# Expert scores as eight more columns of the output projection

## What was changed

The host now gives W_out unturned. On the chip a matrix `center` (identity less 1/128) is built, the gate weights are multiplied by it and become its last 8 columns, and W_out is multiplied by these 136 columns. The projection then gives the centered input to the norm in 128 columns and, in 8 more, the scores before they are divided by the standard deviation; `scale_scores` does that. The score matmuls go, x1h of both halves comes ahead of the copies x1T, and x1l no longer waits for x1T. The fillers ahead of y are spread anew: 2, 2, 1, 7, 10 in place of 6, 7, 10.

```diff
+            def fold_gate():
+                pe.wait_ge(center_built, 1)
+                pe.wait_ge(wout_loaded, 16)
+                pe.wait_ge(z_silu_done, 2)
+                pe.matmul(ps_fold_gate, center[:, 0:P], wgate, start=True, stop=True).then_inc(folded, 1)
+
+            def fold_out():
+                pe.wait_ge(fold_copied, 1)
+                for t in range(2):
+                    last = pe.matmul(ps_fold[:, t], wout_rows[:, t * P:(t + 1) * P], center[:],
+                                     start=(t == 0), stop=(t == 1))
+                last.then_inc(folded, 1)
...
+            def project_input():
+
+                for c in range(NCH):
+                    pe.matmul(ps_out[c // 2][:, c % 2], x_own[:, c * P:(c + 1) * P], center[:],
+                              start=(c % 2 == 0), stop=False)
+
             def project_skip():
-
-                pe.wait_ge(ident_built, 1)
-                for c in range(NCH):
-                    pe.matmul(ps_out[c // 2][:, c % 2 * P:(c % 2 + 1) * P], x_own[:, c * P:(c + 1) * P],
-                              ident[:], start=(c % 2 == 0), stop=False)
-                pe.wait_ge(wout_loaded, 16)
+                pe.wait_ge(fold_copied, 2)
                 pe.wait_ge(skip_ready, 2)
...
-            def score_experts(i):
-                pe.wait_ge(x1_copied, i + 1)
-                for c in (2 * i, 2 * i + 1):
-                    last = pe.matmul(ps_scores[:, c * NE:(c + 1) * NE], x1T[:, c * P:(c + 1) * P], wgate,
-                                     start=True, stop=True)
-                last.then_inc(scores_ready, 1)
...
             project_steps()
+            fold_gate()
+            keep_warm(psC, 2)
+            fold_out()
+            project_input()
+            keep_warm(psC, 2)
             project_skip()
-            keep_warm(psC, 6)
+            keep_warm(psC, 1)
             pe.wait_ge(dt_done, 3)
             keep_warm(psC, 7)
...
             first_expert_high(0)
-            score_experts(0)
             first_expert_low(0)
-            score_experts(1)
             first_expert_high(1)
...
+            high_x1(0)
+            high_x1(1)
             copy_x1(0)
             copy_x1(1)
...
             def low_x1(i):
                 at = slice(i * HALF, (i + 1) * HALF)
                 dve.wait_ge(x1_high, i + 1)
-                dve.wait_ge(x1_copied, i + 1)
...
+            def scale_scores(i):
+
+                dve.wait_ge(x1_rstd_ready, i + 1)
+                at = slice(2 * i, 2 * i + 2)
+                dve.tensor_tensor(lg[:, at], ps_out[i][:, :, P:DS], rstd[:, at].unsqueeze(2).broadcast_to([P, 2, NE]),
+                                  ALU.mult).then_inc(scores_scaled, 1)
...
             weigh_dt(AF)
+            copy_fold_gate()
             weigh_dt(C)
             weigh_dt(AO)
+            copy_fold()
             weigh_decay(C)
...
             norm_x1(1)
+            scale_scores(0)
+            scale_scores(1)
             low_x1(0)
```

More of the change, by code:

```diff
@@ L46, in build @@
     CR = P // 2
+    DS = P + NE
     LEAD_1, NSMALL = lead_1.shape[1], 2 * 7 + 2 * NX + 1
@@ L73, in build @@
         wout_gate = sb("wout_gate", [P, 2 * P + NE])
-        wout, wgate = wout_gate[:, 0:2 * P].rearrange("p (t d) -> p t d", t=2), wout_gate[:, 2 * P:]
+        wout_rows, wgate = wout_gate[:, 0:2 * P], wout_gate[:, 2 * P:]
+        center, wout = sb("center", [P, DS]), sb("wout", [P, 2, DS])
         small_sb = lead[:, 0:NSMALL]
@@ L135, in build @@
         ps_halo = psDC[:, 0:4]
-        ps_out, ps_turn = (psA[:, 0:HALF], psZA[:, 0:HALF]), (psC[:, 0:HALF], psZC[:, 0:HALF])
-        ps_scores, ps_weights = psA[:, 0:NCH * NE], psDF
+        ps_out = tuple(bank[:, 0:2 * DS].rearrange("p (c n) -> p c n", c=2) for bank in (psA, psZA))
+        ps_turn = psC[:, 0:HALF], psZC[:, 0:HALF]
+        ps_fold_gate, ps_fold = psZC[:, 0:NE], psZC[:, NE:NE + 2 * DS].rearrange("p (t n) -> p t n", t=2)
+        ps_weights = psDF
         ps_sum, ps_fin = (psDC[:, 0:HALF], psC[:, 0:HALF]), (psDF[:, 0:HALF], psDO[:, 0:HALF])
@@ L152, in build @@
         cleared, constants_built, ident_built = sem("cleared"), sem("constants_built"), sem("ident_built")
+        center_built, folded, fold_copied = sem("center_built"), sem("folded"), sem("fold_copied")
         idle_cleared, gaps_cleared, pick_built = sem("idle_cleared"), sem("gaps_cleared"), sem("pick_built")
@@ L173, in build @@
             "x1_ready", "x1_turned", "x1_high", "x1_copied", "x1_low"))
-        scores_ready, scores_copied, shifted_ready, exps_ready, routing_steps = (sem(n) for n in (
-            "scores_ready", "scores_copied", "shifted_ready", "exps_ready", "routing_steps"))
+        scores_scaled, shifted_ready, exps_ready, routing_steps = (sem(n) for n in (
+            "scores_scaled", "shifted_ready", "exps_ready", "routing_steps"))
         weights_split, weights_ready, weights_turned, weights_copied, weights_spread = (sem(n) for n in (
@@ L294, in project_steps @@
                 step_from(psDO, DT_AA, AO, stop=True).then_inc(dt_multiplied, 1)
+            def fold_gate():
[9 more added lines that the diff above has]
+                last.then_inc(folded, 1)
             def project_out_part(t, src, c, start, stop):
-                at = slice(c * P, (c + 1) * P)
-                return pe.matmul(ps_out[c // 2][:, c % 2 * P:(c % 2 + 1) * P], src[:, t, at], wout[:, t, :],
+                return pe.matmul(ps_out[c // 2][:, c % 2], src[:, t, c * P:(c + 1) * P], wout[:, t],
                                  start=start, stop=stop)
+            def project_input():
+                for c in range(NCH):
+                    pe.matmul(ps_out[c // 2][:, c % 2], x_own[:, c * P:(c + 1) * P], center[:],
+                              start=(c % 2 == 0), stop=False)
             def project_skip():
-                pe.wait_ge(ident_built, 1)
-                for c in range(NCH):
-                    pe.matmul(ps_out[c // 2][:, c % 2 * P:(c % 2 + 1) * P], x_own[:, c * P:(c + 1) * P],
-                              ident[:], start=(c % 2 == 0), stop=False)
-                pe.wait_ge(wout_loaded, 16)
+                pe.wait_ge(fold_copied, 2)
                 pe.wait_ge(skip_ready, 2)
@@ L321, in turn_x1 @@
             def turn_x1(i):
+                pe.wait_ge(ident_built, 1)
                 for c in (2 * i, 2 * i + 1):
@@ L367, in expert_1 @@
                 if k == 2:
-                    pe.wait_ge(scores_copied, 1)
+                    pe.wait_ge(scores_scaled, 1)
                 if k == 3:
-                    pe.wait_ge(x1_high, 2)
-                    pe.wait_ge(x1_copied, 2)
+                    pe.wait_ge(scores_scaled, 2)
                 if k == 5:
@@ L376, in expert_1 @@
                 mm3(ps_g[k], w13_h[:, k, 0], w13_l[:, k, 0], x1h[:], x1l[:]).then_inc(g_ready, 1)
+                if k == 1:
+                    pe.wait_ge(x1_copied, 2)
                 if k > 3:
@@ L492, in split_b2, with high_x1 @@
                 act.activation(b2_hl[:], b2_raw[:], ACT.Copy).then_inc(b2_high, 1)
+            def high_x1(i):
+                at = slice(i * HALF, (i + 1) * HALF)
+                act.wait_ge(x1_turned, i + 1)
+                act.activation(x1h[:, at], ps_turn[i], ACT.Copy).then_inc(x1_high, 1)
             def copy_x1(i):
                 at = slice(i * HALF, (i + 1) * HALF)
-                act.wait_ge(x1_turned, i + 1)
-                if i == 0:
-                    act.activation(x1h[:, at], ps_turn[i], ACT.Copy).then_inc(x1_high, 1)
+                act.wait_ge(x1_low, i + 1)
                 act.activation(x1T[:, at], ps_turn[i], ACT.Copy).then_inc(x1_copied, 1)
-                if i == 1:
-                    act.activation(x1h[:, at], ps_turn[i], ACT.Copy).then_inc(x1_high, 1)
             def x1_inv_std(i):
@@ L687, in x1_stats @@
                 for c in (2 * i, 2 * i + 1):
-                    last = dve.bn_stats(stats[:, c], ps_out[i][:, c % 2 * P:(c % 2 + 1) * P])
+                    last = dve.bn_stats(stats[:, c], ps_out[i][:, c % 2, 0:P])
                 last.then_inc(x1_sums_done, 1)
@@ L699, in norm_x1 @@
                 for c in (2 * i, 2 * i + 1):
-                    dve.tensor_scalar(r[:, c], ps_out[i][:, c % 2 * P:(c % 2 + 1) * P], mv[:, c, 0:1], rstd[:, c:c + 1],
+                    dve.tensor_scalar(r[:, c], ps_out[i][:, c % 2, 0:P], mv[:, c, 0:1], rstd[:, c:c + 1],
                                       ALU.subtract, ALU.mult).then_inc(x1_ready, 1)
@@ L705, in low_x1, with copy_fold_gate, copy_fold @@
                 dve.wait_ge(x1_high, i + 1)
-                dve.wait_ge(x1_copied, i + 1)
                 dve.tensor_tensor(x1l[:, at], ps_turn[i], x1h[:, at].bitcast(F32), ALU.subtract).then_inc(x1_low, 1)
             flat = lambda t: t[:].rearrange("p c e -> p (c e)")
+            def copy_fold_gate():
+                dve.wait_ge(folded, 1)
+                dve.tensor_copy(center[:, P:DS], ps_fold_gate).then_inc(fold_copied, 1)
+            def copy_fold():
```

(15 more changed lines are left out.)

## The computation

```python
x = layernorm(x + attn(x))               # attn: gated conv and scan, 192 channels; ends in y @ W_out.T
x = layernorm(x + ffn(x))

def ffn(xt):                             # 8 experts, the best 2 of each token, and one shared expert
    scores = softmax(xt @ gate_w.T)      # gate_w: 8 x 128
    top_vals, top_idx = top_k(scores, 2)
    combine = sum(one_hot(top_idx, 8) * top_vals[..., None], axis=1)
    y = sum_e combine[:, e] * ((silu(xt @ w1[e] + b1[e]) * (xt @ w3[e] + b3[e])) @ w2[e] + b2[e])
    z = (silu(xt @ sw1 + sb1) * (xt @ sw3 + sb3)) @ sw2 + sb2
    return y + z
```

## Baseline

| what | value |
|---|---|
| median of the timed executions | 60.04 us (59.88 to 65.1, 3 runs) |
| the profiled execution's own time | 59.84 us |
| its span, slowest core (core 5) | 58.1 us |
| span of the other cores | 57.0 to 58.1 us |
| mean granted TensorE clock of the cores | 0.974 to 1.000 |
| busy TensorE / VectorE / ScalarE / GpSimd | 51.8 / 40.0 / 33.2 / 23.3 us |
| share of the chain that ended last | TensorE 46%, VectorE 7% |

### Profiler output for the unedited kernel

The page is one execution under the profiler, slowest core; times in us unless marked ns, Lnnn a source line. Parts: engine busy times, 40 slices in busy tenths (PEclk is TensorE's granted clock), DMA queues, the critical chain, the costliest instruction groups (busy, mean ns, idle before and its releaser), DMA issues.

```text
span 58.1 us, 920 instructions; the slowest of 8 cores (57.0 to 58.1 us)
## 1 busy us (share of the span) xinstructions
PE 51.8 (89%) x312; PEld 41.3 (71%) x312; DVE 40.0 (69%) x100; ACT 33.2 (57%) x56; POOL 23.3 (40%) x32
## 2 busy tenths in 40 slices
PE   2999999999999999989999999999999999996000
PEld 2994364263499999879979887887879989992000
DVE  3002179996453699995955888958799789928940
ACT  4300466979999992003380697845994667930600
POOL 6896000980000699999910000000964575300000
PEclk9999999999999999999999999999999999999955
DMA  0699989970000000000000000000000000000033
GB/s 0 165 313 196 231 279 300 278 270 26 0 0 11 0 0 0 0 6 0 0 0 0 0 0 0 0 0 0 11 0 0 0 6 0 0 0 0 0 88 92
DMA packets 1988, 3.30 MB, mean 57 GB/s; under 512 B 192, under 2 KB 1216, under 8 KB 1984
## 3 DMA queue, kind: packets, MB, share of 16 engines
q1 hardware_dynamic: 1984, 3.25, 20.0%
HBM read 2.99 MB, written 0.26 MB: 56 GB/s over the span
## 4 chain that ended last, share of the span: by engine, by line
PE 46%; DVE 7%; DVEq 1%; issue 0%
PE psD L226 5%; PE psD L225 5%; PE psD L224 5%; PE psD L231 3%; PE psC L226 2%; PE psC L224 2%; PE psC L225 2%; PE psZA L298 2%; DVE o_tm L796 2%; PE psA L347 2%; PE psZC L226 2%; PE psZC L225 2%; PE psZC L224 2%; PE psZA L347 2%; DVE stats L785 2%; DVE y L674 1%
## 5 line engine op out<-in xcount | busy, mean ns | idle before, releaser
L926 POOL TENSOR_TENSOR h_l<-conv,h_h 128x512 fp32r<-128x512 f32 x2 | 2.5, 1290 | 11.3 <-ACT h_h L536 11.3
L231 PE MATMUL psD<-idle 128*128 128x128 f32 x32 | 5.7, 353 | 1.1 <-DVE idle L594 1.1
L231 PE MATMUL psC<-idle 128*128 128x128 f32 x52 | 6.1, 275 | 0.0
L231 PEld LDWEIGHTS psD<-idle 128*128 128x128 f32 x32 | 5.4, 261 | 1.1 <-DVE idle L594 1.1
L529 ACT ACTIVATE s_act<-psD,lead 128x512 f32<-128x512 f32 x8 | 5.4, 687 | 1.1 <-PE psD L226 0.5
L231 PEld LDWEIGHTS psC<-idle 128*128 128x128 f32 x52 | 6.0, 192 | 0.0
L892 POOL TENSOR_TENSOR decayed_z<-ae,sz 128x512 f32<-128x512 f32 x2 | 2.5, 1279 | 6.5 <-ACT ae L480 6.5
L461 ACT ACTIVATE conv<-psA,lead 128x512 f32<-128x512 f32 x2 | 1.5, 772 | 4.6 <-PE psA L234 4.6
L601 DVE SCALAR_TENSOR_TENSOR conv<-psA,lead,conv 128x511 f32<-128x511 f32 (+1 forms) x4 | 3.0, 748 | 1.5 <-ACT conv L461 1.5
L910 POOL TENSOR_TENSOR w_l<-w_raw,w_h 128x768 fp32r<-128x768 f32 x2 | 3.6, 1810 | 0.0
L506 ACT ACTIVATE log_var<-mv,eps 128x2 f32<-128x2 f32 x2 | 0.6, 298 | 5.3 <-DVE mv L694 5.3
(11 more groups left out here) (203 smaller groups left out, 157.7 us busy)
## 6 DMA issues: line engine op xcount, KB each, us to landing
w_raw<-w_dram SPq DMA_DIRECT2D x3, 384.0 KB, 9.4
w_raw<-w_dram SPq DMA_DIRECT2D x1, 576.0 KB, 8.9
lead<-lead_dram SPq DMA_DIRECT2D x1, 352.0 KB, 3.3
lead<-lead_dram SPq DMA_DIRECT2D x1, 288.5 KB, 3.8
out_dram<-o_tm SPq DMA_DIRECT2D x2, 128.0 KB, 1.9
wdt_sb<-w_dt_dram SPq DMA_DIRECT2D x1, 224.0 KB, 4.9
wout_gate<-w_out_gate_dram SPq DMA_DIRECT2D x1, 132.0 KB, 5.7
wz_sb<-w_z_dram SPq DMA_DIRECT2D x1, 128.0 KB, 4.0
```

Of the source, the lines that this page charges most:

```text
L231: pe.matmul(dst[:, 0:P], idle[:], idle[:], start=True, stop=True)
L926: pool.tensor_tensor(h_l[:, k], h[k], h_h[:, k].bitcast(F32), ALU.subtract).then_inc(hidden_low[k], 1)
```

## On the chip

The kernel now needs 1.5% less time.

The median fell from 59.96 us (the kernel before, with the runs beside this one) to 59.13 us (four runs, 58.93 to 59.19). The ratio is 0.985, 95% interval 0.982 to 0.987. The slowest core's span went from 58.1 to 57.2 us.

What follows compares the result with a forecast made beforehand. The prediction took TensorE to set the pace behind the first layer norm. It summed 60.04 - 0.95 (score matmuls gone) + 0.35 (later y) to about 59.4 us, leaned to 59.3, range 58.6 to 60.1.

Steps and rivals of the forecast that it cites:

- What bounds the kernel there: Behind the first layer norm, TensorE sets the pace without a real gap from 29.71 us to the last layer.
- The gain, forecast 0.95 us: Without both score matmul blocks, the first expert's twelve half-width matmuls take about 1.45 us, not 2.40: 0.95 us less.
- The forecast's 1.45 us: Time for twelve half-width matmuls without score matmuls: twice the last six's 0.79 us, less the start.
- The wait for the copies x1T: The two blocks of score matmuls, at 30.27 and 30.95 us, also wait for the copies x1T; no separate size.
- That nothing else would hold them: ScalarE's x1h of the second half comes ahead of x1T, so nothing else need hold the half-width matmuls.
- The earlier routing: Routing starts earlier by about as much as the half-width matmuls gain; no gain of its own was added.
- The give-back, forecast 0.35 us: Ahead of the norm, projections and fillers behind the second fold copy bring y's second half at 26.3 us, not 25.98.
- Leaning to 59.3: Final forecast set below the sum of about 59.4 us, since some fillers may end earlier.
- The way to slower: Waits for fold copies halve TensorE's granted clock; 6.1 us of projections and fillers double, 65 us; slower by over 2%: 0.05.

## Looking back

### Why the prediction was nearly right, and which term was mis-sized

The main cause of the gain is the TensorE time of the eight score matmuls that the change takes out of a stretch where TensorE works without a gap. Put back with idle data, and everything else of the change kept, they bring the time from 59.13 back to 59.96 us, ratio 1.000 (0.998 to 1.003) to the kernel before.

- **What bounds the kernel there.** The forecast said TensorE, from the first expert's matmuls to the last layer. That held: from the start of the last projection to the first full-width matmul each of the eight cores took about 0.86 us less, and behind it 19.95 to 19.97 us, as before.
- **The gain, forecast 0.95 us.** The twelve half-width matmuls took 1.49 us in place of 2.40, so 0.91 us. The two blocks of four records began 0.46 and 0.45 us before the weight loads that followed them, which is the same sum. The forecast's 1.45 us was near, as it came from six matmuls that already ran without score matmuls between them. The wait for the copies x1T that it named beside their time cost nothing: in the trace before the copies were done at 29.84 and 30.12 us, the two blocks began their loads at 30.14 and 30.84, and no idle time shows ahead of them.
- **That nothing else would hold them.** This needed the new order of the copies. With the scores gone and the old order kept, x1l waits for x1T, and the stretch takes 1.76 us in the trace: 0.64 of the 0.91 us come without the new order, and 0.27 need it. The order alone, with the score matmuls kept, gave no gain: 60.18 us, ratio 1.004.
- **The earlier routing.** It was counted as no gain, and by itself it is none: with it kept and the eight matmuls put back, the time was that of the kernel before. But the rest needs it. TensorE waits for VectorE's fourth product of an expert before it spreads the experts' weights, and VectorE makes that product after the routing. In the trace before, the product ended at 37.61 us and the load that waits for it began at 37.92, so TensorE could have come there at most 0.31 us earlier, not 0.88. By an estimate from these times, routing as late as before would have held it there for about 0.57 us; no run shows how much of that would have reached the end. With the order of the copies changed alone the routing came 0.56 us later, and 0.1 us was lost behind the stretch.
- **The give-back, forecast 0.35 us: the step that was mis-sized.** The forecast let TensorE's own order of wider projections and fillers reach the second half of y at 26.3 us, 0.3 us behind the data. It reached it in time: the last projection started at 25.98 us on the slowest core, as before, and what remains is 0.03 us for the eight wider columns of that half (from its start to the first expert matmul 3.76 us, against 3.73). Four small errors of one direction made the rest. The second fold copy ran right behind VectorE's last product, and the eight projections of the skip term started at 18.34, not 18.5, and took 1.92 us, not 1.95. The 18 fillers took 4.02 us, not 4.15: the 0.23 us for each came from a group's busy time of 5.30 us for 23, which holds the tail of the last one; from start to start they are 0.223 us. The four projections of the first half took 0.93 us, not 0.98. With three fillers less the last projection began at 25.97, behind a wait of 0.18 us for VectorE's product, and the time did not fall (59.19 us).
- **The sum.** 0.91 less 0.03 is 0.88 us, and the trace shows 0.88 at the first full-width matmul (32.11 to 31.23) and 0.9 at the end of the span. The forecast's own sum was 60.04 - 0.95 + 0.35, so 59.44 us, 0.31 above the measured 59.13, because the give-back was 0.32 too large; with 0.91 and 0.03 in place of 0.95 and 0.35 the sum is 59.16. Leaning to 59.3, as some fillers might end earlier, went the right way, without a size for it.
- **The way to slower** was a fall of the granted clock while TensorE waits for the fold. It did not come: the granted clock was 1.00, its upper level of 2.4 GHz, from 16 to 32 us in the trace, and TensorE was busy for 15.96 of these 16 us, as fillers and the input's projection stood in both waits for the copies.

The loads of the two blocks and of what followed them, in the trace before, and the two rows that bear on the routing:

```profile
30.14 0.54 PEld L330 LDWEIGHTS psA<-wout_gate,x1T 128*128 128x128 f32 x4
30.60 0.19 PEld L361 LDWEIGHTS psD<-x1l,w_h 128*128 128x128 f32 x1
...
30.84 0.53 PEld L330 LDWEIGHTS psA<-wout_gate,x1T 128*128 128x128 f32 x4
31.29 0.19 PEld L355 LDWEIGHTS psD<-x1h,w_h 128*128 128x128 f32 x1
...
36.87 0.74 DVE L763 SCALAR_TENSOR_TENSOR term<-psC,lead,s_act 128x512 f32<-128x512 f32 x1
...
37.92 0.19 PEld L347 LDWEIGHTS psZA<-cT,pick_r 128*128 128x128 f32 x1
```

A score matmul did not cost its few columns but what a wide matmul costs; the load of its weights is the likely reason, which no run isolates. One of 8 columns shows as two records of 8 columns, each with its own load of 128 columns, and a block of two such matmuls took 0.46 us, 0.115 us a record. That is what a 256-column record of the experts takes from start to start (0.11 to 0.12 us). The Trainium skill, in "TensorE: Matmul & The Clock Gate", section "LDWEIGHTS (loading the stationary operand)", gives the time of a load in ns as the columns of the stationary operand over 1.2. By that, an estimate, four loads of 128 columns take 0.43 us, and the trace's 0.46 is near it.

As eight more columns of a matmul whose weights are loaded anyway, a projection pays far less for them: the eight projections of the skip term took 1.92 us from 18.34 to 20.26, against 1.79 us (16.75 to 18.54) with 128 columns, 0.016 us a matmul. But all 20 projections are wider, and the fold is new: by an estimate 0.32 us for the columns, and 0.14 and 0.47 us for the fold's two groups of records (15.84 to 15.98 and 16.50 to 16.97), 0.93 us in all. That is as much TensorE time as the 0.91 us taken out. The gain is not less work but its place: nearly all of it now lies where TensorE would otherwise run fillers until VectorE's products come.

### What to carry to other kernels

A matmul of 8 columns that loads full weights took here as long as one of 256, while a few extra columns of a matmul that is there already were cheap. Folding them in had its own price, so the change paid because it moved the work out of the stretch that paces the end, to where the engine has time to spare. Price such a change by the start-to-start distance in the stretch that paces the end, not by busy time: here the busy time of TensorE fell by 0.6 us and the span by 0.9. When a forecast adds up an engine's queue against the arrival of its data, compare the two ends; the later one counts. Where fillers stand in the queue, as here, the chain of waits did not tell which one it was; taking three of them out did.

### What the runs showed that was not expected

The new order of the copies is worth 0.27 us in the trace when the score matmuls are gone, and costs when they are kept (ratio 1.004): 0.1 us in the trace as they then wait for x1T, and 0.1 us as the routing comes later. Yet routing that started 1.2 us earlier brought nothing when it was kept with the eight matmuls put back: with TensorE as late as before, the expert stage did not wait for the routing.
